# Counting edges into an adjacency matrix: a ring of five slots of two chunks in place of two of five, and groups written out

## The chip, the cores and the metric

The kernel runs on one core of one Trainium2 chip. The metric is the device time of one execution in microseconds, lower is better. A time given for a kernel is the median of its runs.

## The reference, cut to what matters

The program is one block of a graph network: a layer norm, a mixture of graph experts, an attention mixer and a small integer unit. Only the graph's sums matter here:

```python
edge_index = jnp.stack([src, dst])            # 40000 edges, dst sorted ascending
deg  = segment_sum(ones, dst, num_segments=1250)
aggr = segment_sum(h[src], dst, num_segments=1250) * inv_deg   # for every expert and layer
```

The kernel replaces the gather and the segment sum by a matrix product with the matrix of counts adj[src, dst], and the first stage makes that matrix from the edge lists. dst is drawn as 1250 u^2, so that low nodes have many edges and high ones few.

## The kernel before

**What is counted.** The 1250 nodes are 10 tiles of 125. The 40000 edges are 320 chunks of 125 edges, one edge on each partition. For each chunk there is `row_hot` (125 edges x 125, a one where the source's row in its tile is), made once for all chunks. The destinations are taken in 25 groups of 50 nodes; with the 10 source tiles a group has 500 columns (`GW`). For a chunk and a group, `key_hot` (125 edges x 500, bf16) has a one at the edge's place in the group, if it has one there. TensorE adds row_hot^T x key_hot over the group's chunks in one PSUM bank of five, and ScalarE copies the bank to `adjT`.

**Which chunks.** Since dst is sorted, a group needs only a stretch of chunks. VectorE works it out at run time and packs three numbers for each group into `ranges`: the first chunk, the number of rounds and the rounds of all groups before. A round is ten chunks (`ROUND_CHUNKS`). There are 43 rounds in these data: 7, 3, 3, 2, 2 for the first five groups, 2 each for the next six, 1 each for the last fourteen.

**The order of work.** Each engine takes its instructions in order. On VectorE `key_hots` (L325) reads the group's entry from `ranges` into registers (`decode`, L158), and loops over the rounds: for each half of the ring it waits on `slots_free` (L331) and makes five key_hot (L333). On TensorE `count_group` (L351) reads the entry too, waits on `banks_free`, opens the bank with a matmul of zeros (L355) and loops over the rounds: wait for `rows_ready` (L358 to L360), and for each half wait on `hots_ready` (L360) and five matmuls (L362), the last of which frees the half; a matmul of two zero columns (L365) closes the group. On ScalarE `keep_counts` (L204) copies a closed bank, and `group_keys` (L201) makes the next group's `group_key` for it, the key column shifted to the group, five groups ahead.

The first five groups are written out. Then VectorE normalises x and TensorE turns it (L338 to L348, L378 to L385). The other twenty groups run in a loop of four turns over five written-out groups, `Fori(1, GROUP_TURNS)` (L345, L386, ScalarE L234). In that loop the group's number is a register, so the address of the entry, the wait value of `banks_free` and ScalarE's places are worked out by register instructions. The count of rounds is known at run time alone, so the inner loop over rounds is a loop of the engine (L327, L356), and each round works out in registers which chunk it reads (one instruction ahead of each comparison and each matmul) and which value of the semaphore it waits for.

Of the kernel before, what the change touches and what calls it, by code (L numbers as in the profile page):

```python
# [17 lines left out]
BF16 = mybir.dt.bfloat16  # L18
I32 = mybir.dt.int32
ACT = mybir.ActivationFunctionType  # L20
ALU = mybir.AluOpType
# [5 lines left out]
P = N // T  # L27
# [7 lines left out]
CE = 125  # L35
NC = E // CE
CQ, CR = 4, NC // 4
DG = 50
NG = N // DG
GW = DG * T  # L40
ROUND = 1.5 * 2 ** 23
BANKS = 5
# [2 lines left out]
assert BANKS * DG == SPAN  # L45

HALF = 5
ROUND_CHUNKS = 2 * HALF
ROW_BLOCK_BITS = 4  # L50
ROW_BLOCK = 1 << ROW_BLOCK_BITS
ROW_BLOCKS_DVE = 10
# [49 lines left out]
def stage_index_and_count(nc, m, x, src, dst, xn_dram, adj_dram):  # L102

    LO, TURNS_LESS = (1 << LO_BITS) - 1, (1 << LOOP_BITS) - 1
    GROUP_TURNS = NG // BANKS
    ROW_BLOCKS = NC // ROW_BLOCK
    with ExitStack() as ctx:
        def sb(name, shape, dt=F32):
            return ctx.enter_context(nc.sbuf_tensor(name, shape, dt))
# [7 lines left out]
        row_hot = nc.alloc_sbuf_tensor_at("row_hot", [CE, NC, P], BF16, offset=m.at_parts)  # L117
# [24 lines left out]
        rng = sb("rng", [1, 6, NG])  # L142
        shift_i = sb("shift_i", [P, NG], I32)
        off_squared = sb("off_squared", [CE, 2, ROW_BLOCK, P], BF16)
        key_hot = sb("key_hot", [CE, 2, HALF, GW], BF16)
        group_key = sb("group_key", [CE, BANKS, NC])
        zeros = sb("zeros", [CE, GW], BF16)

# [6 lines left out]
        keys_ready, rows_ready, hots_ready, slots_free = sem("keys_ready"), sem("rows_ready"), sem("hots_ready"), sem("slots_free")  # L155
        group_counted, banks_free, zeroed = sem("group_counted"), sem("banks_free"), sem("zeroed")

        def decode(eng, g):  # L158
            entry = eng.value_load(m.ranges[0:1, bass.ds(g, 1)], min_val=0, max_val=(1 << 24) - 1)
            return entry & LO, ((entry >> LO_BITS) & TURNS_LESS) + 1, entry >> (LO_BITS + LOOP_BITS)  # L160

        def first_chunk(lo, j):
# [4 lines left out]
        with nc.Block() as block:  # L167
# [31 lines left out]
            @block.scalar  # L199
            def _(act):  # L200
                def group_keys(g, bank):  # L201
                    nc.scalar.activation(group_key[:, bank, :], m.keyT[:], ACT.Identity, bias=m.shift[0:CE, bass.ds(g, 1)]).then_inc(keys_ready, 1)

                def keep_counts(turn, bank):  # L204
                    act.wait_ge(group_counted, turn * BANKS + bank + 1)
                    act.wait_ge(group_counted, 1)
                    nc.scalar.activation(m.adjT[:, bass.ds(turn, 1), :, bank * DG:(bank + 1) * DG].rearrange("p o s d -> p (o s) d"),
                                         m.ps[0:P, bank, 0:GW].rearrange("p (d s) -> p s d", s=T),
                                         ACT.Copy).then_inc(banks_free, 1)

                act.sem_inc(banks_free, BANKS)
                act.sem_inc(rows_ready, ROW_BLOCKS_DVE)
                act.wait_ge(consts_made, 8)
                act.wait_ge(edges_copied, 1)
                for bank in range(BANKS):
                    group_keys(bank, bank)
                for n in range(ROW_BLOCKS_DVE, ROW_BLOCKS):
                    for c in range(ROW_BLOCK):
                        at = n * ROW_BLOCK + c
                        nc.scalar.activation(off_squared[:, n % 2, c, :], m.hot[0:CE, 0:P], ACT.Square, bias=m.src_rowT[:, at:at + 1], scale=-1.0)  # L220
                    act.drain()
                    nc.scalar.activation(row_hot[:, n * ROW_BLOCK:(n + 1) * ROW_BLOCK, :], off_squared[:, n % 2], ACT.Relu,
                                         bias=m.ones[0:CE, 0:1], scale=-1.0).then_inc(rows_ready, 1)
                for bank in range(BANKS):
                    keep_counts(0, bank)
                    group_keys(BANKS + bank, bank)
                act.wait_ge(var_ready, 1)
                nc.scalar.activation(std[:], mv[:, :, 1], ACT.Sqrt, bias=m.eps_col[0:P, :]).then_inc(std_made, 1)
                for t in range(T):
                    act.wait_ge(xn_turned, t + 1)  # L230
                    nc.scalar.activation(m.xnT[:, :, tile(t)],
                                         m.ps[:, 5 + t % 3, 0:D // 128 * P].rearrange("p (k n) -> p k n", k=K),
                                         ACT.Copy).then_inc(xnT_copied, 1)
                with act.Fori(1, GROUP_TURNS - 1) as turn:  # L234
                    for bank in range(BANKS):
                        keep_counts(turn, bank)
                        group_keys(turn * BANKS + (BANKS + bank), bank)
                for bank in range(BANKS):
                    keep_counts(GROUP_TURNS - 1, bank)

            @block.vector
            def _(vec):
# [59 lines left out]
                at, width = 1, 1  # L302
# [19 lines left out]
                                            ALU.is_equal)  # L322
                vec.drain()

                def key_hots(turn, bank):  # L325
                    lo, rounds, before = decode(vec, turn * BANKS + bank)
                    with vec.Fori(0, rounds) as j:  # L327
                        at = first_chunk(lo, j)
                        vec.wait_ge(keys_ready, turn * BANKS + bank + 1)
                        for half in range(2):  # L330
                            vec.wait_ge(slots_free, (before + j) * 2 + half + 1)  # L331
                            for b in range(HALF):
                                last = nc.vector.tensor_scalar(key_hot[:, half, b, :], m.hot[0:CE, :],  # L333
                                                               group_key[:, bank, bass.ds(at + half * HALF + b, 1)], None, ALU.is_equal)
                            last.then_inc(hots_ready, 1)

                for bank in range(BANKS):
                    key_hots(0, bank)  # L338
                for h in range(2):
                    vec.wait_ge(x_loaded[h], 32)  # L340
                emit_norm_stats(nc, vec, std_made, var_ready, 1, x_in, st, mv, rstd, std)
                for t in range(T):
                    nc.vector.tensor_scalar(m.xn[:, t, :], x_in[:, t, :], mv[:, t, 0:1], rstd[:, t:t + 1],
                                            ALU.subtract, ALU.mult).then_inc(xn_ready, 1)
                with vec.Fori(1, GROUP_TURNS) as turn:  # L345
                    for bank in range(BANKS):
                        key_hots(turn, bank)

            @block.tensor
            def _(pe):  # L350
                def count_group(turn, bank):  # L351
                    acc = m.ps[0:P, bank, 0:GW]
                    lo, rounds, before = decode(pe, turn * BANKS + bank)
                    pe.wait_ge(banks_free, turn * BANKS + bank + 1)
                    nc.tensor.matmul(acc, zeros[:, 0:P], zeros[:], start=True, stop=False)  # L355
                    with pe.Fori(0, rounds) as j:  # L356
                        at = first_chunk(lo, j)
                        pe.wait_ge(rows_ready, ((at + ROUND_CHUNKS - 1) >> ROW_BLOCK_BITS) + 1)  # L358
                        for half in range(2):
                            pe.wait_ge(hots_ready, (before + j) * 2 + half + 1)  # L360
                            for b in range(HALF):
                                last = nc.tensor.matmul(acc, row_hot[:, bass.ds(at + half * HALF + b, 1), :].rearrange("p o n -> p (o n)"),  # L362
                                                        key_hot[:, half, b, :], start=False, stop=False)
                            last.then_inc(slots_free, 1)
                    nc.tensor.matmul(acc[:, 0:2], zeros[:, 0:P], zeros[:, 0:2], start=False, stop=True).then_inc(group_counted, 1)  # L365

                pe.sem_inc(slots_free, 2)
                pe.wait_ge(consts_made, 8)
                pe.wait_ge(edge_cols_ready, 1)
                for n, a in enumerate((src_row, key)):  # L370
                    for q in range(CQ):
                        last = nc.tensor.transpose(m.ps[0:CE, 6 + n, q * CR:(q + 1) * CR], a[:, q, :], m.ident[0:CR, 0:CR])
                last.then_inc(edges_turned, 1)
                pe.wait_ge(zeroed, 1)
                pe.wait_ge(ranges_ready, 1)
                for bank in range(BANKS):
                    count_group(0, bank)
                for t in range(T):  # L378
                    pe.wait_ge(xn_ready, t + 1)
                    if t >= 3:  # L380
                        pe.wait_ge(xnT_copied, t - 2)
                    for k in range(K):
                        last = nc.tensor.transpose(m.ps[:, 5 + t % 3, k * P:(k + 1) * P], m.xn[:, t, k * 128:(k + 1) * 128],
                                                   m.ident[0:P, 0:P])
                    last.then_inc(xn_turned, 1)  # L385
                with pe.Fori(1, GROUP_TURNS) as turn:  # L386
                    for bank in range(BANKS):
                        count_group(turn, bank)

# [1861 lines left out]
```

## Time and profile before

| | us |
|---|---|
| median of 3 runs (2076.41 to 2086.34) | 2082.97 |
| the profiled execution | 2078.46 |
| its span, first to last instruction | 2076.6 |
| counting, groups 0 to 4, TensorE from 42.68 | until 99.61 |
| normalisation and turning of x | until 114.29 |
| counting, groups 5 to 10 (two rounds each) | until 158.11 |
| counting, groups 11 to 24 (one round each) | until 208.48 |

Times are read from the start of the span. The counting stage is the first of five; the next begins behind a barrier at about 209 us.
### The profile page before, as it was taken

The numbers are of one execution on the slowest core, as the hardware profiler recorded it, in microseconds if no ns is written. First come the engines' busy times: TensorE is split into PE (matmuls) and PEld (weight loads), VectorE is DVE, ScalarE is ACT, GpSimd is POOL, SyncE is SP. The second block draws the span as 40 slices with busy tenths as digits, with TensorE's granted clock in tenths as the row PEclk, the third lists the DMA queues.
The fourth block names the chain that finished last, engine by engine and source line by source line (L and its number), as shares of the span: only waits on it lengthen the run. The fifth ranks groups of instructions, "written<-read, shape, count | busy, mean of one in ns | idle before, by whom it ended". The sixth has DMA issues, their size and how long they took to land. (4 is left out here: it accounts for less than half of the span.)

```text
span 2076.6 us, 26808 instructions
## 1 busy us (share of the span) xinstructions
PE 1867.6 (90%) x9514; PEld 1507.0 (73%) x9515; DVE 893.1 (43%) x1804; ACT 632.9 (30%) x1170; POOL 581.7 (28%) x502
## 2 busy tenths in 40 slices
PE   2777897999999999996999988999998998899994
PEld 1344456888888878884779887788777898778883
DVE  8877721111111113654656545522275654562236
ACT  7722112111112121101554652222256365232210
POOL 0000214231414133311622102544454121064422
PEclk9999999999999999998999999999999999999997
DMA  2010502131412046723560200111137211011012
GB/s 59 1 50 0 161 0 87 56 131 40 146 40 106 36 172 230 196 96 107 144 199 26 91 21 0 41 41 41 59 79 190 99 54 59 1 41 41 23 53 65
DMA packets 76957, 160.11 MB, mean 77 GB/s; under 512 B 10128, under 2 KB 25162, under 8 KB 75218
## 3 DMA queue, kind: packets, MB, share of 16 engines
q1 hardware_dynamic: 76858, 158.80, 24.3%
q8 instruction: 61, 1.00, 0.2%
q14 instruction: 38, 0.31, 0.1%
HBM read 103.24 MB, written 55.53 MB: 76 GB/s over the span
## 5 line engine op out<-in xcount | busy, mean ns | idle before, releaser
L578 PE MATMUL ps<-yT,wslot 128*128 128x500 f32 (+1 forms) x576 | 207.3, 360 | 8.2 <-ACT qpT L1603 4.9
L580 PE MATMUL ps<-yT,wslot 128*128 128x500 f32 (+1 forms) x576 | 205.8, 357 | 0.0
L579 PE MATMUL ps<-yT,wslot 128*128 128x500 f32 (+1 forms) x576 | 205.7, 357 | 0.0
L828 PE MATMUL ps<-g,adj 125*128 125x512 f32 (+1 forms) x800 | 187.9, 397 | 3.5 <-issue 3.5
L828 PEld LDWEIGHTS ps<-g,adj 125*128 125x128 f32 (+1 forms) x800 | 151.3, 189 | 40.0 <-issue 3.9
L1954 POOL TENSOR_TENSOR wslot<-mix_landing,wslot 128x512 fp32r<-128x512 f32 x96 | 127.0, 1353 | 181.8 <-ACT wslot L1540 181.8
L1959 POOL TENSOR_TENSOR hidT<-qpT,hidT 128x500 fp32r<-128x500 f32 (+1 forms) x96 | 103.2, 1079 | 213.7 <-DVE hidT L1744 213.7
L1603 ACT ACTIVATE qpT<-ps,all_cols 128x500 f32<-128x500 f32 (+1 forms) x96 | 58.1, 610 | 313.7 <-PE ps L580 267.7
L362 PE MATMUL ps<-key_hot,row_hot 125*125 125x500 bf16 x430 | 105.6, 385 | 46.6 <-DVE key_hot L333 36.1
L578 PE MATMUL ps<-parts,w 128*128 128x500 f32 (+1 forms) x384 | 136.3, 355 | 6.1 <-DVE bl L947 6.1
L579 PE MATMUL ps<-parts,w 128*128 128x500 f32 (+1 forms) x384 | 136.1, 354 | 0.0
L580 PE MATMUL ps<-parts,w 128*128 128x500 f32 (+1 forms) x384 | 136.1, 354 | 0.0
L333 DVE TENSOR_SCALAR key_hot<-hot,group_key 125x500 bf16<-125x500 f16 x430 | 115.5, 344 | 39.9 <-PE ps L362 37.0
L578 PEld LDWEIGHTS ps<-yT,wslot 128*128 128x128 f32 x576 | 110.7, 192 | 25.8 <-ACT qpT L1603 5.3
L578 PE MATMUL ps<-wslot,hidT 128*128 128x512 f32 (+1 forms) x320 | 128.0, 400 | 0.0
L579 PE MATMUL ps<-wslot,hidT 128*128 128x512 f32 (+1 forms) x320 | 127.4, 398 | 0.0
L580 PE MATMUL ps<-wslot,hidT 128*128 128x512 f32 (+1 forms) x320 | 127.2, 397 | 0.0
L580 PE MATMUL ps<-w,hT 128*128 128x512 f32 (+1 forms) x320 | 126.4, 395 | 0.0
L578 PE MATMUL ps<-w,hT 128*128 128x512 f32 (+1 forms) x320 | 126.2, 394 | 0.0
L579 PE MATMUL ps<-w,hT 128*128 128x512 f32 (+1 forms) x320 | 126.1, 394 | 0.0
L362 PEld LDWEIGHTS ps<-key_hot,row_hot 125*125 x430 | 58.4, 136 | 90.1 <-issue 71.8
L579 PEld LDWEIGHTS ps<-yT,wslot 128*128 128x128 f32 x576 | 111.0, 193 | 15.3
(275 smaller groups left out, 3635.3 us busy)
## 6 DMA issues: line engine op xcount, KB each, us to landing
mix_landing<-in_L_mix_W SPq DMA_DIRECT2D x16, 1024.0 KB, 5.1
qk_dram<-qk_parts SPq DMA_DIRECT2D x128, 125.0 KB, 2.4
g_dram<-staged SPq DMA_DIRECT2D x40, 256.0 KB, 2.0
u_dram<-staged SPq DMA_DIRECT2D x40, 256.0 KB, 2.0
g_in<-g_dram SPq DMA_DIRECT2D x40, 256.0 KB, 3.6
u_in<-u_dram SPq DMA_DIRECT2D x40, 256.0 KB, 2.7
k_stack<-qk_dram SPq DMA_DIRECT2D x8, 1250.0 KB
q_stack<-qk_dram SPq DMA_DIRECT2D x8, 1250.0 KB
```

The lines of the kernel that those rows point to most:

```text
L333: last = nc.vector.tensor_scalar(key_hot[:, half, b, :], m.hot[0:CE, :], group_key[:, bank, bass.ds(at + half * HALF + b, 1)], None, ALU.i ...
L362: last = nc.tensor.matmul(acc, row_hot[:, bass.ds(at + half * HALF + b, 1), :].rearrange("p o n -> p (o n)"), key_hot[:, half, b, :], star ...
L578: nc.tensor.matmul(out, lhs_high, rhs_high, start=first, stop=False)
L579: nc.tensor.matmul(out, lhs_high, rhs_low, start=False, stop=False)
L580: return nc.tensor.matmul(out, lhs_low, rhs_high, start=False, stop=last)
L828: last = nc.tensor.matmul(m.ps[0:counts.shape[1], t % 2, :], counts if exact else counts.bitcast(F32), part if exact else part.bitcast(F32 ...
L1603: nc.scalar.activation(tmp[:, n % 2, 0:cn], m.ps[:, 4 + n % 4, 0:cn], ACT.Gelu, bias=b1_col(i, b * K + f))\
L1954: last = pool.tensor_tensor(slots[SLOT[n]][:, 1, k], landing[:, k], slots[SLOT[n]][:, 0, k].bitcast(F32), ALU.subtract)
L1959: pool.tensor_tensor(dst, tmp[:, n % 2, 0:width], high.bitcast(F32), ALU.subtract).then_inc(low_ready, 1)
```

## The change

The ring `key_hot` holds the same ten chunks, now as five slots of two chunks (`SLOTS`, `SLOT_CHUNKS`) in place of two halves of five. `slots_free` and `hots_ready` are counted, and waited for, per slot: five waits in a round on each engine in place of two. The loops over turns go: all 25 groups are written out on VectorE, TensorE and ScalarE, with the group's number a constant. The inner loops over rounds stay. On VectorE and TensorE the entry of the following group is read ahead of the loop of a group, and TensorE opens the following group's bank there too (`open_bank`).

```diff
-HALF = 5
-ROUND_CHUNKS = 2 * HALF
+SLOTS, SLOT_CHUNKS = 5, 2
+ROUND_CHUNKS = SLOTS * SLOT_CHUNKS
...
-        key_hot = sb("key_hot", [CE, 2, HALF, GW], BF16)
+        key_hot = sb("key_hot", [CE, SLOTS, SLOT_CHUNKS, GW], BF16)
...
-            entry = eng.value_load(m.ranges[0:1, bass.ds(g, 1)], min_val=0, max_val=(1 << 24) - 1)
+            entry = eng.value_load(m.ranges[0:1, g:g + 1], min_val=0, max_val=(1 << 24) - 1)
...
-                with act.Fori(1, GROUP_TURNS - 1) as turn:
+                for turn in range(1, GROUP_TURNS):
                     for bank in range(BANKS):
                         keep_counts(turn, bank)
-                        group_keys(turn * BANKS + (BANKS + bank), bank)
-                for bank in range(BANKS):
-                    keep_counts(GROUP_TURNS - 1, bank)
+                        if turn + 1 < GROUP_TURNS:
+                            group_keys(turn * BANKS + (BANKS + bank), bank)
...
-                def key_hots(turn, bank):
-                    lo, rounds, before = decode(vec, turn * BANKS + bank)
+                def key_hots(g, entry):
+                    lo, rounds, before = entry
+                    bank = g % BANKS
                     with vec.Fori(0, rounds) as j:
                         at = first_chunk(lo, j)
-                        vec.wait_ge(keys_ready, turn * BANKS + bank + 1)
-                        for half in range(2):
-                            vec.wait_ge(slots_free, (before + j) * 2 + half + 1)
-                            for b in range(HALF):
-                                last = nc.vector.tensor_scalar(key_hot[:, half, b, :], m.hot[0:CE, :],
-                                                               group_key[:, bank, bass.ds(at + half * HALF + b, 1)], None, ALU.is_equal)
+                        vec.wait_ge(keys_ready, g + 1)
+                        for s in range(SLOTS):
+                            vec.wait_ge(slots_free, (before + j) * SLOTS + s + 1)
+                            for b in range(SLOT_CHUNKS):
+                                last = nc.vector.tensor_scalar(key_hot[:, s, b, :], m.hot[0:CE, :],
+                                                               group_key[:, bank, bass.ds(at + s * SLOT_CHUNKS + b, 1)], None, ALU.is_equal)
                             last.then_inc(hots_ready, 1)
 
-                for bank in range(BANKS):
-                    key_hots(0, bank)
+                entry = decode(vec, 0)
+                for g in range(BANKS):
+                    following = decode(vec, g + 1)
+                    key_hots(g, entry)
+                    entry = following
...
-                with vec.Fori(1, GROUP_TURNS) as turn:
-                    for bank in range(BANKS):
-                        key_hots(turn, bank)
+                for g in range(BANKS, NG):
+                    following = decode(vec, g + 1) if g + 1 < NG else None
+                    key_hots(g, entry)
+                    entry = following
...
-                def count_group(turn, bank):
-                    acc = m.ps[0:P, bank, 0:GW]
-                    lo, rounds, before = decode(pe, turn * BANKS + bank)
-                    pe.wait_ge(banks_free, turn * BANKS + bank + 1)
-                    nc.tensor.matmul(acc, zeros[:, 0:P], zeros[:], start=True, stop=False)
+                def open_bank(g):
+                    pe.wait_ge(banks_free, g + 1)
+                    nc.tensor.matmul(m.ps[0:P, g % BANKS, 0:GW], zeros[:, 0:P], zeros[:], start=True, stop=False)
+
+                def count_group(g, entry):
+                    acc = m.ps[0:P, g % BANKS, 0:GW]
+                    lo, rounds, before = entry
                     with pe.Fori(0, rounds) as j:
                         at = first_chunk(lo, j)
                         pe.wait_ge(rows_ready, ((at + ROUND_CHUNKS - 1) >> ROW_BLOCK_BITS) + 1)
-                        for half in range(2):
-                            pe.wait_ge(hots_ready, (before + j) * 2 + half + 1)
-                            for b in range(HALF):
+                        for s in range(SLOTS):
+                            pe.wait_ge(hots_ready, (before + j) * SLOTS + s + 1)
+                            for b in range(SLOT_CHUNKS):
...
-                for bank in range(BANKS):
-                    count_group(0, bank)
+                entry = decode(pe, 0)
+                open_bank(0)
+                for g in range(BANKS):
+                    following = decode(pe, g + 1)
+                    open_bank(g + 1)
+                    count_group(g, entry)
+                    entry = following
...
-                with pe.Fori(1, GROUP_TURNS) as turn:
-                    for bank in range(BANKS):
-                        count_group(turn, bank)
+                for g in range(BANKS, NG):
+                    if g + 1 < NG:
+                        following = decode(pe, g + 1)
+                        open_bank(g + 1)
+                    count_group(g, entry)
+                    entry = following
```

## Rows read from the trace of the kernel before

**Rows 1.** The page's first line.
```profile
span 2076.6 us, 26808 instructions
```
**Rows 2.** Groups by line, 40 to 210 us: shapes, count | busy, mean | idle before, releasers.
```profile
L333 DVE TENSOR_SCALAR key_hot<-hot,group_key 125x500 bf16<-125x500 f16 x430 | 115.5, 344 | 39.9 <-PE ps L362 37.0 <-issue 1.9 <-ACT group_key L202 1.0
L362 PE MATMUL ps<-key_hot,row_hot 125*125 125x500 bf16 x430 | 105.6, 385 | 46.6 <-DVE key_hot L333 36.1 <-issue 8.9 <-ACT row_hot L222 1.0
```
**Rows 3.** Order of time, PE, first stretch: start, duration, instructions [idle before, releaser].
```profile
42.68 5.46 PE L362 MATMUL ps<-key_hot,row_hot 125*125 125x500 bf16 x15 [22.99 <-DVE key_hot L333]
...
59.70 2.54 PE L362 MATMUL ps<-key_hot,row_hot 125*125 125x500 bf16 x10 [0.59 <-DVE key_hot L333]
62.84 2.53 PE L362 MATMUL ps<-key_hot,row_hot 125*125 125x500 bf16 x10 [0.60 <-DVE key_hot L333]
...
66.67 2.33 PE L362 MATMUL ps<-key_hot,row_hot 125*125 125x500 bf16 x10 [0.42 <-issue]
...
99.61 0.16 PE L365 MATMUL ps<-zeros 125*125 125x2 bf16 x1
```
**Rows 4.** Order of time, PE, second stretch.
```profile
114.29 0.42 PE L355 MATMUL ps<-zeros 125*125 125x500 bf16 x1 [0.96 <-issue]
...
158.11 0.42 PE L355 MATMUL ps<-zeros 125*125 125x500 bf16 x1 [0.64 <-issue]
...
161.63 0.42 PE L355 MATMUL ps<-zeros 125*125 125x500 bf16 x1 [0.36 <-issue]
...
191.09 0.42 PE L355 MATMUL ps<-zeros 125*125 125x500 bf16 x1 [0.78 <-ACT adjT L207]
...
205.45 0.42 PE L355 MATMUL ps<-zeros 125*125 125x500 bf16 x1 [0.44 <-issue]
...
208.48 0.16 PE L365 MATMUL ps<-zeros 125*125 125x2 bf16 x1
```
**Rows 5.** Order of time, DVE, first stretch.
```profile
61.28 2.68 DVE L333 TENSOR_SCALAR key_hot<-hot,group_key 125x500 bf16<-125x500 f16 x10 [0.46 <-PE ps L362]
...
85.25 2.68 DVE L333 TENSOR_SCALAR key_hot<-hot,group_key 125x500 bf16<-125x500 f16 x10 [1.04 <-ACT group_key L202]
```
**Rows 6.** PE's queue, 186.8 to 193.3, by line: count, ns min/median/max, first to last start.
```profile
L362 PEldq FUSED_REGOPS  x10: 51/55/65, 187.9 to 189.2; - x10
L356 PEldq FUSED_REGOPS  x1: 63/63/63, 189.4 to 189.4; - x1
L356 PEldq ALU_OP  x2: 36/36/36, 189.5 to 189.6; - x2
L159 PEldq TENSOR_LOAD <-ranges x1: 307/307/307, 190.3 to 190.3; - x1
L362 PEldq FUSED_REGOPS  x10: 51/55/65, 191.9 to 193.2; - x10
```
**Rows 7.** PE's queue between two rounds of group 0, 61.4 to 62.9.
```profile
L356 PEldq FUSED_REGOPS  x1: 59/59/59, 61.5 to 61.5; - x1
L362 PEldq FUSED_REGOPS  x2: 56/60/65, 62.7 to 62.9; - x2
```
**Rows 8.** DVE's queue, 85.0 to 88.1 and 189.0 to 191.1.
```profile
L333 DVEq FUSED_REGOPS  x10: 57/57/151, 85.0 to 86.4; - x10
L331 DVEq FUSED_REGOPS  x1: 172/172/172, 87.3 to 87.3; - x1
...
L331 DVEq FUSED_REGOPS  x1: 193/193/193, 189.2 to 189.2; - x1
L333 DVEq ALU_OP  x1: 45/45/45, 189.4 to 189.4; - x1
L333 DVEq FUSED_REGOPS  x10: 57/57/129, 189.5 to 190.9; - x10
```
**Rows 9.** Order of time, ACT: the first copy of a bank.
```profile
83.14 0.57 ACT L207 ACTIVATE adjT<-ps 125x500 f32<-125x500 f32 x1
```
**Rows 10.** DVE's queue, 118 to 121, the read of an entry.
```profile
L159 DVEq TENSOR_LOAD <-ranges x1: 1101/1101/1101, 118.6 to 118.6; - x1
```
**Rows 11.** DMA of all queues, 158 to 209 us.
```profile
DMA packets 0, 0.00 MB, mean 0 GB/s; under 512 B 0, under 2 KB 0, under 8 KB 0
```

More of the change, by code:

```diff
@@ L201, in group_keys @@
                 def group_keys(g, bank):
-                    nc.scalar.activation(group_key[:, bank, :], m.keyT[:], ACT.Identity, bias=m.shift[0:CE, bass.ds(g, 1)]).then_inc(keys_ready, 1)
+                    nc.scalar.activation(group_key[:, bank, :], m.keyT[:], ACT.Identity, bias=m.shift[0:CE, g:g + 1]).then_inc(keys_ready, 1)
                 def keep_counts(turn, bank):
@@ L206, in keep_counts @@
                     act.wait_ge(group_counted, 1)
-                    nc.scalar.activation(m.adjT[:, bass.ds(turn, 1), :, bank * DG:(bank + 1) * DG].rearrange("p o s d -> p (o s) d"),
+                    nc.scalar.activation(m.adjT[:, turn, :, bank * DG:(bank + 1) * DG],
                                          m.ps[0:P, bank, 0:GW].rearrange("p (d s) -> p s d", s=T),
@@ L358, in count_group @@
                         pe.wait_ge(rows_ready, ((at + ROUND_CHUNKS - 1) >> ROW_BLOCK_BITS) + 1)
-                        for half in range(2):
-                            pe.wait_ge(hots_ready, (before + j) * 2 + half + 1)
-                            for b in range(HALF):
-                                last = nc.tensor.matmul(acc, row_hot[:, bass.ds(at + half * HALF + b, 1), :].rearrange("p o n -> p (o n)"),
-                                                        key_hot[:, half, b, :], start=False, stop=False)
+                        for s in range(SLOTS):
+                            pe.wait_ge(hots_ready, (before + j) * SLOTS + s + 1)
+                            for b in range(SLOT_CHUNKS):
+                                last = nc.tensor.matmul(acc, row_hot[:, bass.ds(at + s * SLOT_CHUNKS + b, 1), :].rearrange("p o n -> p (o n)"),
+                                                        key_hot[:, s, b, :], start=False, stop=False)
                             last.then_inc(slots_free, 1)
                     nc.tensor.matmul(acc[:, 0:2], zeros[:, 0:P], zeros[:, 0:2], start=False, stop=True).then_inc(group_counted, 1)
-                pe.sem_inc(slots_free, 2)
+                pe.sem_inc(slots_free, SLOTS)
                 pe.wait_ge(consts_made, 8)
```

## The prediction, made before the change was run

> **What bounds the kernel now.** I read the page first. The program spans 2076.6 us [rows 1], the profiled execution took 2078.46 us and the median of the three runs shown is 2082.97 us, so sums made against this execution are carried to the median by adding 4.5 us. The change touches only the counting stage, whose end holds up everything behind it (the next stage starts with a barrier), so a microsecond won there is a microsecond of the whole.
>
> The groups by line say that VectorE's 430 key_hot comparisons idle 39.9 us, mostly on TensorE, and TensorE's 430 counting matmuls idle 46.6 us, mostly on VectorE (23.0 us of it is the start) [rows 2]. That looks like a ring that is too short. It is true of only a part of the stage, which the order of time shows. The 43 rounds of ten chunks fall on 25 groups as 7, 3, 3, 2, 2 (first stretch, 42.68 to 99.61), then, after the normalisation, six groups of 2 and fourteen of 1 (114.29 to 208.48) [rows 3, 4].
>
> Inside a group the ring is the limit. Rounds start 3.14 us apart on TensorE (59.70, 62.84), VectorE has 2.68 us of work in one and waits 0.46 us for TensorE, TensorE 2.53 us and waits 0.60 us for VectorE [rows 3, 5]. The two wait for each other in turn: half filled, half read, half filled again.
>
> In groups of one round nobody waits for a key_hot. The opening matmul of 205.45 follows that of 191.09 by four periods of 3.59 us, and the idle time ahead of it is called "issue" [rows 4]. The register instructions of TensorE's own queue fill that period without a hole: ten address computations 187.9 to 189.2, the loop's end from 189.4 and its arithmetic at 189.5 and 189.6, the next range read at 190.3, the next ten from 191.9 [rows 6]. TensorE's sequencer, which takes its instructions in order, is the bound there, at 3.59 us for some 2.5 us of matmuls. At every fifth group the turn loop adds some 0.4 us (the opening at 191.09 comes after 0.78 us of idle time, that of 205.45 after 0.44), so the mean is (205.45 - 161.63)/12 = 3.65 us [rows 4].
>
> **The change part by part.** So the change must be priced in sequencer time, and three questions decide: what a round costs once the ring no longer limits it, what the three more waits of a round cost, and what writing the groups out saves.
>
> *The ring.* Slots of two chunks give VectorE a slot back after about 0.6 (two comparisons) + 0.6 (two matmuls) + two handovers, under 2 us, while it comes round to that slot only after five slots, 5 x 2 x 0.26 = 2.6 us. The mutual wait goes. What is late next is the slower of the two sequencers. TensorE: from the first address to the loop's end 187.9 to 189.4, 1.5 us [rows 6]; from the loop's end to the first address of the next round 61.5 to 62.7, 1.2 us [rows 7]; together 2.7 us. VectorE: 85.0 to 87.3 and 189.2 to 189.5, 2.3 + 0.3 = 2.6 us [rows 8].
>
> *Three more waits a round, on each engine.* A wait on a register value needs its own arithmetic instruction ahead of it, as now at each half. Two such on TensorE start 0.1 us apart and last 36 ns [rows 6]. I take 0.1, 0.3 us a round: TensorE 2.95 us (the sums above read to finer than a tenth), VectorE 2.9 us. TensorE bounds narrowly, VectorE's comparisons (2.6 us) do not. Bounds for one wait: 0.036 us, its own duration, and 0.2 us, the step from VectorE's heavier register instruction at 189.2 to the next line at 189.4 [rows 8]. Below nothing is excluded, since an instruction is added. 0.1 is nearest because it is the same instruction on the same engine.
>
> *Groups written out.* The range's address needs no register arithmetic any more, nor the wait on banks_free: two instructions of TensorE a group less, 0.2 us, and the turn loop's 0.4 us every fifth group goes, 0.1 us a group on average.
>
> *Range and bank ahead.* The decode and the opening matmul move in front of the loop of the group before, on the same in-order queue. Nothing runs beside them that did not before, so moving costs and saves nothing, with one exception: the first two decodes and openings fall into TensorE's idle time ahead of its first counting matmul at 42.68 [rows 3], and the last group has none to do for a successor, so one of the 20 of the second stretch goes from the path, about 0.7 us. What queues behind the moved steps: on TensorE the group's own matmuls (the next bank is free by then, its last user being four groups back, except bank 0 for the sixth group, which ScalarE begins to empty at 83.14 [rows 9]; TensorE asks for it before the fifth group's rounds, near 90 by the sum below), on VectorE the first comparisons, which start some 0.7 us later for the second range read (an estimate from the read of 0.31 us at 190.3 and its arithmetic [rows 6]), made up by the first handover after two comparisons in place of five (3 x 0.26 us). ScalarE's copies use fixed places now; ScalarE waits for TensorE anyway. No DMA and no other queue moves.
>
> *The sum.* First stretch: now 99.61 - 42.68 = 56.93 us. After: 12 rounds inside groups x 2.95 + 4 group changes x 3.65 + 2.4 for the last round = 52.4, and 0.4 because TensorE at first follows VectorE's pace: 52.8, a gain of 4.1. (A change of group costs 3.83 now, 62.84 to 66.67 [rows 3].) Two-round groups: now (158.11 - 114.29)/6 = 7.30 [rows 4], after 2.95 + 3.65 = 6.60; six of them, gain 4.2. One-round groups: 3.65 now, 3.65 + 0.3 - 0.2 - 0.1 = 3.65 after; fourteen of them, gain 0. The last decode: gain 0.7. Code: ten written bodies become 25. VectorE now shows two stalls that look like the passage to new code: 1.04 us ahead of 85.25, put down to a group_key of ScalarE that was written long before [rows 5], and a range read of 1.10 us [rows 10] where TensorE's took 0.31 [rows 6]; some three more of about 0.5 us are mostly covered by the ring's five slots, and I charge 0.6. Gain 4.1 + 4.2 + 0 + 0.7 - 0.6 = 8.4 us. Predicted: 2078.5 - 8.4 = 2070.1 in the measure of the profiled execution, **2074.5 us** as a median, 0.4% faster. What 0.1 us less or more on each of the 129 added waits means is 12.9 us, more than the whole gain, so this term sets the range: at 0.036 us the gain is 16.7 us (2066), at 0.2 us it is a loss of 4.5 us (2087.5).
>
> The jump back of the turn loop passes over five written bodies. The code stayed loaded: no DMA packet at all moved between 158 and 209 us [rows 11], though two such jumps lie there. By the Trainium skill (Runtime: NRT & Kernel Launch, Instruction fetch mechanics) prefetch is sequential and a taken branch to code outside the two loaded pages waits for a fetch; by that rule writing out would save a fetch a turn on top of the 0.4 us, and the trace disagrees for a loop of this size.
>
> **The rivals.**
>
> *The sequencers get out of the way* (what the words of the change suggest). If reading ahead hid the decode and the opening, and address work ran beside queued matmuls, VectorE's comparisons alone would bound: 43 x 2.6 us + 25 x 0.4 us = 122 us in place of 56.9 + 94.2 = 151.1, a gain of 29: 2054 us. For it: the idle totals of [rows 2]. Against it: the hole-free register instructions of [rows 6].
>
> *Cheap waits*: 0.036 us each, 2066 us, if the added arithmetic falls into moments when the sequencer waits anyway. That can be so in groups of several rounds, hardly in the fourteen of one.
>
> *The ring was not worth its waits* (the change doesn't do what it says): 0.2 us a wait, 2087.5 us. For it: every hot wait that does block costs a wake-up, and VectorE's pace of 2.9 us is so close to TensorE's that TensorE may block at many slots.
>
> *Slower: code that is not there yet.* If each written body met its code cold, at the 0.8 us that the slow range read took over a usual one [rows 6, 10], 25 bodies on the bound engine cost 20 us: 2094.5 us. It decides from 0.75 us a body upward. Against it: five bodies in a row are written out already ahead of 99.61 and VectorE shows one such stall in them (85.25) [rows 5]. By the skill's same section a taken branch whose target isn't loaded waits for a fetch; the 18 returns of the inner loops are taken branches, which points to this side where a body lies across pages.
>
> **How the numbers follow.** Forecast 0.50, its own range 2069 to 2080; sequencers out of the way 0.08; cheap waits 0.15; dear waits 0.19; cold code 0.08. A measurement of this kernel tells about 0.5% (10.4 us, the three runs lie 9.9 us apart) from no change. Faster by more than that (below 2072.6) are the first rival, cheap waits and 0.1 of the forecast's lower end: 0.33. Slower (above 2093.4): cold code, 0.08. Within: 0.59. The range leaves out the first rival, cold code and a little of both wait rivals' ends: 2063 to 2087.
>
> **What would show it.** The changed profile should have rounds inside a group at about 2.95 us on TensorE with no wait of VectorE for a slot; one-round groups still at 3.6 to 3.7 us with idle time called "issue" and register instructions without a hole; the first stretch near 53 us and the second near 89; opening matmuls ahead of the previous group's counting. One-round groups clearly under 3.4 us, or rounds at 2.6, would say that the sequencer was not the bound; idle time of TensorE before key_hot in one-round groups, or long range reads, that VectorE or the code is. It is wrong too if the stages behind give the gain back.

## The result

The changed kernel takes 2073.59 us (median of 5 runs, 2070.38 to 2074.94) against 2080.42 of the kernel before in the same series (2076.41 to 2086.34): ratio 0.9961 [0.9947, 0.9975]. Its profiled execution took 2074.94 us, 3.5 less than that of before. A second series gave 0.9976 [0.9964, 0.9987]. Both gains lie inside the 0.5% that the prediction called no change, but both intervals leave out 1.

The page's first line and the groups by line of the changed kernel, 40 to 202 us, answer to [rows 1, 2]:

```profile
span 2073.1 us, 26937 instructions
```
```profile
L333 DVE TENSOR_SCALAR key_hot<-hot,group_key 125x500 bf16<-125x500 f16 x430 | 115.4, 347 | 32.5 <-PE ps L368 29.9 <-issue 2.5
L368 PE MATMUL ps<-key_hot,row_hot 125*125 125x500 bf16 x430 | 102.2, 384 | 43.7 <-DVE key_hot L333 40.9 <-issue 2.4 <-ACT row_hot L222 0.4
```

By these totals almost nothing has changed: the two engines still idle 32.5 and 43.7 us, mostly on each other. The order of time on TensorE shows what has, beside [rows 3, 4]:

```profile
42.57 6.17 PE L368 MATMUL ps<-key_hot,row_hot 125*125 125x500 bf16 x20 [22.18 <-DVE key_hot L333]
...
55.20 2.33 PE L368 MATMUL ps<-key_hot,row_hot 125*125 125x500 bf16 x10 [0.64 <-DVE key_hot L333]
58.16 2.33 PE L368 MATMUL ps<-key_hot,row_hot 125*125 125x500 bf16 x10 [0.63 <-DVE key_hot L333]
61.13 2.33 PE L368 MATMUL ps<-key_hot,row_hot 125*125 125x500 bf16 x10 [0.64 <-DVE key_hot L333]
63.30 0.17 PE L371 MATMUL ps<-zeros 125*125 125x2 bf16 x1
63.95 0.42 PE L357 MATMUL ps<-zeros 125*125 125x500 bf16 x1 [0.48 <-issue]
64.78 2.33 PE L368 MATMUL ps<-key_hot,row_hot 125*125 125x500 bf16 x10 [0.41 <-DVE key_hot L333]
...
95.95 0.16 PE L371 MATMUL ps<-zeros 125*125 125x2 bf16 x1
...
187.41 0.42 PE L357 MATMUL ps<-zeros 125*125 125x500 bf16 x1 [0.47 <-issue]
...
191.02 0.42 PE L357 MATMUL ps<-zeros 125*125 125x500 bf16 x1 [0.46 <-issue]
...
198.68 2.33 PE L368 MATMUL ps<-key_hot,row_hot 125*125 125x500 bf16 x10 [0.64 <-DVE key_hot L333]
200.84 0.16 PE L371 MATMUL ps<-zeros 125*125 125x2 bf16 x1
```

Rounds inside a group start 2.96 us apart (55.20, 58.16, 61.13) in place of 3.14. One-round groups still take about 3.6 (187.41, 191.02). The stage ends at 200.84 in place of 208.48: 7.6 us earlier. But this profiled execution is only 3.5 us shorter. Matmul against matmul, the changed kernel stays 7.0 us ahead of before until 850 us and is 2.4 ahead at 908. The experts' stage gave 4.6 us back. It begins where VectorE waits for the first u_in (a term of its sum that lies in DRAM) of a burst of transfers. The row of before, and under it that of the changed kernel (order of time, VectorE):

```profile
853.27 0.75 DVE L975 SCALAR_TENSOR_TENSOR o_gnn<-ps,inv_col,u_in 125x512 f32<-125x512 f32 x1 [5.58 <-DMA u_in<-u_dram]
```
```profile
849.30 0.75 DVE L989 SCALAR_TENSOR_TENSOR o_gnn<-ps,inv_col,u_in 125x512 f32<-125x512 f32 x1 [8.62 <-DMA u_in<-u_dram]
```

That is 3.0 us more of waiting. TensorE idles 3.09 us with it, until 850.1, and from 851.7 to 855.1 us its granted clock is 0.50, 1.2 in place of 2.4 GHz, which before doesn't show there. The stretch 851.7 to 855.1 us of before, then of the changed kernel (busy times and counts of PE, PEld, DVE, ACT and POOL, the granted clock, the DMA share and GB/s):

```profile
851.70:855.10 3.40, 3.34 (x15) 2.41 (x14) 1.66 (x3) 0.63 (x1) 0.18 (x1) 1.00 1.06 262
```
```profile
851.70:855.10 3.40, 3.40 (x10) 2.63 (x9) 3.31 (x3) 0.63 (x1) 2.16 (x2) 0.51 0.83 237
```

TensorE starts 10 matmuls there in place of 15. Half the speed for 3.4 us is 1.7 us (an estimate), which with the longer wait makes up the 4.6.

### The profile page after: what moved, and what is told of

Read it like the earlier page. It is cut to its first block and busy times, and to the rows that moved or that the text cites. A ratio compares the mean times of both kernels' runs of the same rounds, so it can differ in the third digit from the quotient of the medians.

```text
span 2073.1 us, 26937 instructions
## 1 busy us (share of the span) xinstructions
PE 1866.3 (90%) x9514; PEld 1507.5 (73%) x9514; DVE 894.6 (43%) x1803; ACT 632.1 (30%) x1170; POOL 581.2 (28%) x502
## 5 line engine op out<-in xcount | busy, mean ns | idle before, releaser
L368 PE MATMUL ps<-key_hot,row_hot 125*125 125x500 bf16 x430 | 102.2, 384 | 43.7 <-DVE key_hot L333 40.9
L333 DVE TENSOR_SCALAR key_hot<-hot,group_key 125x500 bf16<-125x500 f16 x430 | 115.4, 347 | 32.5 <-PE ps L368 29.9
L592 PEld LDWEIGHTS ps<-yT,wslot 128*128 128x128 f32 x576 | 110.6, 192 | 25.8 <-ACT qpT L1617 5.4
L593 PEld LDWEIGHTS ps<-yT,wslot 128*128 128x128 f32 x576 | 110.9, 193 | 15.2
L594 PEld LDWEIGHTS ps<-yT,wslot 128*128 128x128 f32 x576 | 110.6, 192 | 15.3
```

The source lines that it names most:

```text
L333: last = nc.vector.tensor_scalar(key_hot[:, s, b, :], m.hot[0:CE, :], group_key[:, bank, bass.ds(at + s * SLOT_CHUNKS + b, 1)], None, ALU. ...
L368: last = nc.tensor.matmul(acc, row_hot[:, bass.ds(at + s * SLOT_CHUNKS + b, 1), :].rearrange("p o n -> p (o n)"), key_hot[:, s, b, :], sta ...
L592: nc.tensor.matmul(out, lhs_high, rhs_high, start=first, stop=False)
L593: nc.tensor.matmul(out, lhs_high, rhs_low, start=False, stop=False)
L594: return nc.tensor.matmul(out, lhs_low, rhs_high, start=False, stop=last)
```

## The experiments

The stage figures below are worked out from TensorE's order of time. A stretch runs from its first counting matmul to its last closing matmul; a two-round or one-round group is the mean distance of first counting matmuls (groups 5 to 10, and 11 to 22). Ratios are to the kernel before.

| kernel | first stretch | second | two-round | one-round | ratio |
|---|---|---|---|---|---|
| before | 56.9 | 93.4 | 7.30 | 3.65 | |
| changed | 53.4 | 89.8 | 6.73 | 3.69 | 0.9961 [0.9947, 0.9975] |
| changed, again | 53.1 | 89.9 | 6.73 | 3.69 | 0.9976 [0.9964, 0.9987] |
| ring alone | 53.7 | 94.6 | 6.97 | 3.89 | 1.0018 [1.0007, 1.0029] |
| written out alone | 57.3 | 90.2 | 7.06 | 3.51 | 1.0026 [1.0012, 1.004] |
| written out, ahead, old ring | 57.1 | 90.2 | 7.08 | 3.51 | 1.0027 [1.0016, 1.0039] |
| before, code moved by 30 | 56.9 | 93.7 | 7.36 | 3.64 | 1.0025 [1.0011, 1.0039] |
| old ring, moved by 77 | 57.3 | 91.8 | 7.37 | 3.50 | 0.9976 [0.9964, 0.9987] |
| ring alone, moved by 226 | 53.6 | 94.6 | 6.97 | 3.89 | 0.9971 [0.9961, 0.9981] |
| changed, moved by 32 | 53.5 | 89.3 | 6.65 | 3.69 | 1.0005 [0.9997, 1.0014] |
| changed, rows awaited once | 53.8 | 84.6 | 6.36 | 3.46 | 0.9936 [0.9924, 0.9948] |
| the same, three slots | 52.8 | 82.9 | 6.43 | 3.28 | 0.9918 [0.9899, 0.9937] |

**The parts by themselves.** Four kernels: the ring alone, on before; the groups written out alone; written out with range and bank ahead and the old ring; and the changed kernel again. The third is the changed kernel with one line edited:

```diff
-SLOTS, SLOT_CHUNKS = 5, 2
+SLOTS, SLOT_CHUNKS = 2, 5
```

> The kernel before with nothing but the ring changed: five slots of two chunks; turn loop, decode and opening as before. Sequencer theory (TensorE's queue of register instructions is the bound, an added wait costs it 0.1 us): rounds inside a group 2.96 us as in the changed kernel (3.14 before), one-round groups 3.65 + 0.3 = 3.95 us, first stretch 53.4 us, second stretch 94.2 - 6 x 0.18 + 20 x 0.3 - 6 x 0.4 (less waiting at group changes) = about 97; in all about level with before, 0 to 2 us faster. Rival (the hand-over of the ring is the limit everywhere, so more slots help everywhere): one-round groups 3.3 us or less and 8 us or more faster than before.

> Groups written out alone: the ring of two halves of five, decode and opening at the head of their own group as before. Sequencer theory: rounds inside a group 3.14 us as before, one-round groups 3.65 - 0.26 = 3.4 us, second stretch about 90, first stretch 56.9 as before; 3.5 to 4.5 us faster than before. Rival (written-out code is code that isn't there yet, or the turn loop cost nothing): one-round groups 3.6 us or more, no gain.

> The changed kernel with two slots of five in place of five of two: written out, decode and opening ahead. Sequencer theory: reading and opening ahead are the same instructions on the same queue, so it differs from the written-out kernel by the last decode alone, 0.7 us; one-round groups 3.4 us; second stretch 89 to 90; 4 to 5 us faster than before and so 3 to 4 slower than the change. Rival (the decode and opening are hidden when they stand ahead): one-round groups 2.7 to 3.0 us, 6 to 10 us faster than the written-out kernel.

> The changed kernel a second time. The counting stage ends at 200.8 us as in its first profile (7.6 us earlier than before); in that profile only 3.5 us of it are left at the end of the span, the rest is lost between 838 and 990 us. If that loss is chance of the clock's granted stretches, this profile shows other stretches at half clock there and another remainder, and the ratio over five rounds is near 0.9965; if it is a consequence of the change, the same stretches at half clock near 851 and 961 us come again and the ratio is near 0.998.

The sequencer theory says that the register instructions of TensorE's queue set the pace. The stage mostly did as it has it: the ring shortens rounds inside groups and costs 0.24 us in a one-round group (3.65 to 3.89); writing out gives 0.14 back, where 0.26 was expected. Reading and opening ahead changes nothing in a typical one-round group (3.51 with and without). All three parts end the stage earlier than before does, and yet all three programs are slower, by 0.2 to 0.3%. So the totals were missed, and something behind the stage had to explain it. All three fetch code on TensorE's queue and idle 5.4 to 5.8 us near 870 us, where before does neither. In two of them the profile puts this idle time down to POOL's g, but in the ring alone a branch of TensorE's own queue starts at 866.9, takes 4.87 us and so ends just ahead of the matmul at 871.94. The changed kernel's second profile again has the longer wait and the half clock (from 851.3 us), so what it gives back near 850 us is no chance of one execution.

**Where the code stands.** A later loop of TensorE's, over the experts (L834 of before), holds 2 x 2 x 200 matmuls with a weight load each, 1600 instructions and more; a packet of TensorE's instruction queue (q8 in the DMA views) brings 16 KB, after every 256 instructions on average (44 gaps of the mixer's stage, 1013.6 to 2026.4). Such 256 instructions are called a page here. By the instructions that still follow each packet, a count good to a few instructions, the later code of the ring alone stands some 30 instructions further on in these pages than before's (three more slot waits in ten written bodies), that of both old-ring kernels some 77 back, and that of the changed kernel within a few of before's. The placement theory says that this place decides what the later loop costs. Waits long satisfied, in time that TensorE idles ahead of the counting, move all later code; two of them make one instruction:

```diff
                 last.then_inc(edges_turned, 1)
+                for _ in range(60):
+                    pe.wait_ge(edge_cols_ready, 1)
                 pe.wait_ge(zeroed, 1)
```

> The kernel before, with 30 more instructions on TensorE (waits that are long satisfied) put behind the eight transposes of the edge columns, where TensorE is idle until 42.6 us: nothing of the counting changes, but all later TensorE code stands 30 instructions further on, as it does in the run of the ring alone, whose bodies are 30 instructions longer. Placement theory: the counting stage is that of the kernel before to 0.5 us (last close 165.8 us behind the first matmul), and yet the run loses 5 to 6 us between 850 and 880 us, with at least three more instruction packets on TensorE's queue there than before's one and an idle time of 5 to 6 us ahead of the adjacency matmuls; time 2085 to 2086, ratio 1.002 to 1.0035. Rival, the loss of the ring alone came from its rounds, its clock or the DMA burst: no packet more, ratio 1.000 to within 0.0015.

> The run of the old ring with written-out groups and the openings ahead, plus 77 instructions on TensorE in the same idle time, so that the later TensorE code stands at the same place in its pages of 256 instructions as in the kernel before (three pages on). Placement theory: the stage as in that run (57.1 and 90.2 us, one-round groups 3.5 us), and the loss of 5 to 6 us at 850 to 880 us gone with its packets; time 2078 to 2080, ratio 0.9985 to 0.9997. Rival, written-out groups cost it elsewhere: 1.0027 again.

> The changed kernel with 32 more instructions in TensorE's idle time ahead of the stage, so that its later code stands 30 instructions further on in its pages than that of the kernel before. Placement theory: stage as in the changed kernel (53.4 and 89.8 us, to 0.5), three or more instruction packets on TensorE's queue at 855 to 885 us and 5 to 6 us lost there; time 2079 to 2081.5, ratio 0.9993 to 1.0005: the whole gain gone. Rival, written-out groups are indifferent to it: 0.996 to 0.9976 as before.

> The run of the ring alone with 226 more instructions in TensorE's idle time (24 us by 0.106 us each in the run of the old ring moved by 77, which ends before 42 us), so that with its own 30 the later code stands one whole page of 256 on, as in the kernel before. Placement theory: stage as in the ring alone (53.7 and 94.6 us), the packets at 864 to 886 us and the 5 to 6 us gone; time 2076 to 2079, ratio 0.9975 to 0.9990, so that the ring alone is a gain. Rival, the ring costs it elsewhere: 1.0018 again.

The placement theory held in all four in direction and in the place of the loss, though several sizes lay outside what was expected (the old ring moved by 77 came to 0.9976 for 0.9985 to 0.9997). Before, moved by 30, loses 0.25% with an unchanged stage; the changed kernel, moved by 32, loses its whole gain; the two slow parts, moved to where before stands, become faster than before. The counting's own code moves too, which changed the old ring's second stretch (91.8 us in place of 90.2). Well placed, the ring alone can't be told from the whole change by the ratio (0.9971 against 0.9961 and 0.9976), though its stage ends 3.9 us later. The loop's return and the branch into the expert's half (`pe.If`, four executions) show what is lost; count and ns min/median/max, in before and in before moved by 30:

```profile
L834 PEldq COMPARE_BRANCH  x1: 230/230/230, 864.1 to 864.1; - x1
...
L838 PEldq COMPARE_BRANCH  x4: 202/1850/3549, 769.6 to 910.6; - x4
```
```profile
L836 PEldq COMPARE_BRANCH  x1: 3587/3587/3587, 865.2 to 865.2; - x1
...
L840 PEldq COMPARE_BRANCH  x4: 3387/3640/5867, 769.4 to 919.3; - x4
```

In before, the return takes 0.23 us, and of the four branches two take 0.2 us and two 3.5, the loop's first pass; in the moved one the return takes 3.6 and the second pass pays again, up to 5.9 us. The DMA view, 850 to 985 us, has no packet of TensorE's instruction queue in before; here are those of the moved kernel, and then TensorE's order of time in the moved before, the moved changed kernel and the moved ring alone:

```profile
q8 instruction: 9, 0.15, 0.5%
```
```profile
875.08 25.22 PE L830 MATMUL ps<-g,adj 125*128 125x512 f32 x100 [5.65 <-issue]
```
```profile
869.05 31.25 PE L844 MATMUL ps<-g,adj 125*128 125x512 f32 x127 [5.92 <-issue]
```
```profile
852.95 47.44 PE L830 MATMUL ps<-g,adj 125*128 125x512 f32 x203 [1.33 <-DVE o_gnn L977]
```

The first two idle near 870 us for want of instructions; the ring alone, well placed, runs through. This is what the Trainium skill (Runtime: NRT & Kernel Launch, Instruction fetch mechanics) says of a taken branch to code that isn't loaded: execution waits for the fetch. The trace agrees with that, and not with its window of two pages: this loop of over six pages takes its second pass in before without one fetch on TensorE's queue, and pays for fetches there when 30 instructions shift its borders.

Matmul against matmul, each badly placed kernel falls 7.6 to 8.1 us behind its well placed partner between 860 and 880 us. That is some 2 us more than the idle time. In the moved before the granted clock was 0.50 from 871.8 to 878.6 us, which is from within the idle time to 3.5 us past it; before had 1.00 there.

**The bound of the stage.** Half of the columns left out:

> The changed kernel with only the first 250 of the 500 columns of each chunk compared and multiplied (half of the counts are left out), all instructions and waits as they are. Sequencer theory: a round goes by the instructions that the two sequencers hand out, so one-round groups stay at 3.6 us (3.4 to 3.7), in-group rounds at 2.9 (2.7 to 3.0), the stage at 53 and 88 to 90 us. Rival, the data paths set the pace (500 columns of matmul, 0.21 us, and 500 of compare, 0.26 us a chunk): in-group rounds fall to 2.0 to 2.4 us, one-round groups to 2.8 or less, and the stage to under 45 and 72 us.

TensorE's order of time in that kernel:

```profile
48.97 2.34 PE L368 MATMUL ps<-key_hot,row_hot 125*125 125x250 bf16 x10 [0.60 <-DVE key_hot L333]
51.91 2.34 PE L368 MATMUL ps<-key_hot,row_hot 125*125 125x250 bf16 x10 [0.60 <-DVE key_hot L333]
54.87 2.34 PE L368 MATMUL ps<-key_hot,row_hot 125*125 125x250 bf16 x10 [0.62 <-DVE key_hot L333]
```

Rounds of 2.94 to 2.96 us with half the columns, stretches of 52.6 and 89.3 us: the pace is that of the changed kernel. For VectorE this is an answer. Its ten comparisons fall from 2.68 to 2.04 us, and it waits longer for TensorE, 0.92 us a round in place of 0.27. The changed kernel, and under it the half columns (order of time, VectorE):

```profile
56.15 2.68 DVE L333 TENSOR_SCALAR key_hot<-hot,group_key 125x500 bf16<-125x500 f16 x10 [0.27 <-PE ps L368]
```
```profile
55.85 2.04 DVE L333 TENSOR_SCALAR key_hot<-hot,group_key 125x250 bf16<-125x250 f16 x10 [0.92 <-PE ps L368]
```

For TensorE it is none: its ten matmuls take 2.34 us, as with all columns (2.33), and this run had the lower clock. The granted clock of the second stretch (114 to 198 us) was 0.50, 1.2 GHz, in place of 1.00. In the first stretch the view says 1.00, but the weight loads took 199 ns there, as in the second (200) and not as in the changed kernel (135), and its matmuls start 0.21 us apart in both stretches, so the first most likely ran at 1.2 GHz too. Half the columns at half the clock left TensorE's data path as busy as ever. That it doesn't set the pace by itself is shown by instructions added, above, and taken out, below: in before and in the ring alone the ten matmuls of a one-round group take 2.33 us, and still the three more waits lengthen the group by 0.24 us. Half the columns at 2.4 GHz were not measured.

**Fewer instructions.** If the sequencer is the bound, instructions taken out must pay. The wait for row blocks leaves the rounds of the second stretch (two register instructions a round), and then the ring gets three slots of 4, 3 and 3. Waits in idle time keep the later code of both where the changed kernel has it:

```diff
-pe.wait_ge(rows_ready, ((at + ROUND_CHUNKS - 1) >> ROW_BLOCK_BITS) + 1)
+if g < BANKS:
+    pe.wait_ge(rows_ready, ((at + ROUND_CHUNKS - 1) >> ROW_BLOCK_BITS) + 1)
...
+pe.wait_ge(rows_ready, ROW_BLOCKS)          # ahead of group BANKS
```

> The changed kernel with TensorE's wait for the row blocks taken once ahead of the second stretch (and 40 instructions in its idle time, to keep the later code where it stands), the ring of five as it is. Sequencer theory: a register move and an address operation of 0.2 us less in each of the 26 rounds of the second stretch, 0.2 to 0.25 us a round: one-round groups 3.38 to 3.45 us, two-round groups 6.3 to 6.4, the first stretch unchanged at 53.4, the second 84 to 85; time 2069 to 2071, ratio 0.9935 to 0.9955. Rival, VectorE's compares and handovers set the pace of single rounds: one-round groups stay at 3.6 and the ratio at 0.996 to 0.9976.

> The changed kernel with three slots of 4, 3 and 3 chunks, TensorE's wait for the row blocks (four instructions a round) taken once ahead of the second stretch in place of in every round of it, and 90 instructions in TensorE's idle time so that later code stands in its pages as in the changed kernel. Sequencer theory: two waits and two handovers less in each round take 0.2 us, the row wait another 0.25 us in the second stretch: first stretch 50 to 51 us, second 79 to 83, one-round groups 3.15 to 3.3, stage end at 187 to 191 us (200.8 in the changed kernel). If the later stages take nothing more back than from the changed kernel: 2062 to 2065 us, ratio 0.991 to 0.993. Rival, the burst of transfers at 830 to 850 us ends when it ends and an earlier start waits it out: the offset shrinks there by more than the 4.6 us that the changed kernel lost, 2068 to 2072, ratio 0.994 to 0.996.

TensorE's order of time in a two-round group of the changed kernel, and then with the rows awaited once:

```profile
138.27 2.32 PE L368 MATMUL ps<-key_hot,row_hot 125*125 125x500 bf16 x10 [0.41 <-DVE key_hot L333]
141.20 2.33 PE L368 MATMUL ps<-key_hot,row_hot 125*125 125x500 bf16 x10 [0.61 <-DVE key_hot L333]
```
```profile
136.38 2.33 PE L369 MATMUL ps<-key_hot,row_hot 125*125 125x500 bf16 x10 [0.19 <-issue]
139.08 2.33 PE L369 MATMUL ps<-key_hot,row_hot 125*125 125x500 bf16 x10 [0.38 <-DVE key_hot L333]
...
155.16 0.42 PE L357 MATMUL ps<-zeros 125*125 125x500 bf16 x1 [0.47 <-issue]
155.82 2.33 PE L369 MATMUL ps<-key_hot,row_hot 125*125 125x500 bf16 x10 [0.23 <-issue]
...
158.57 0.42 PE L357 MATMUL ps<-zeros 125*125 125x500 bf16 x1 [0.42 <-issue]
```

VectorE's work is the same, and yet the second round of a group follows 2.70 us behind the first in place of 2.93, the typical one-round group falls from 3.6 to 3.4 us (155.16, 158.57), and the second stretch falls by 5.2 us, in the range expected. So TensorE's instructions set the pace inside groups as well. Three slots gave less than expected: 0.18 us more in a one-round group, but rounds inside groups alternate between 2.8 and 3.1 us, the first stretch took 52.8 in place of 50 to 51, and the stage ended at 194.8 in place of 187 to 191. VectorE waits 0.35 to 0.40 us in such a round in place of 0.27; that the engines wait for each other again with slots of four is likely, but not shown. At 2065.5 us (2063.36 to 2069.66) it is faster than before and the changed kernel; against the rows awaited once (2067.49 us) its interval overlaps, so the three slots' own worth is not shown.

**What before does by itself.** The 4.6 us given back could have been a lucky first profile of before, so it was profiled again, unchanged:

> The kernel before, profiled a second time. In its first profile the wait for the first u_in between 838 and 854 us was 5.6 us; in all later profiles of other kernels whose TensorE code stands well it was 8.4 to 8.9, whenever their counting stage ended. Theory that the first profile caught the burst of transfers on a good day: 8 to 9 us here too, the span 3 us or more longer at 2079 to 2081 us, and so what the changed kernel seemed to give back there was largely not its own. Rival, the burst answers to where the stage ends: 5.6 us and 2076 to 2077 us again. Ratio 1.000 to within 0.0015 by both.

```profile
853.12 0.75 DVE L975 SCALAR_TENSOR_TENSOR o_gnn<-ps,inv_col,u_in 125x512 f32<-125x512 f32 x1 [5.77 <-DMA u_in<-u_dram]
```

It was not luck there: 5.77 us again, and 8.87 in the changed kernel's second profile. The span was 3.1 us longer for another reason. Windows of 1205 to 1225 us, first profile and second (columns as in the windows above):

```profile
1205.00:1225.00 20.00, 16.76 (x138) 15.33 (x137) 9.11 (x22) 9.70 (x21) 3.27 (x3) 1.00 0.16 53
```
```profile
1205.00:1225.00 20.00, 17.15 (x101) 16.31 (x101) 6.62 (x16) 7.14 (x15) 2.40 (x2) 0.66 0.17 53
```

At 0.66 (a mean of the two levels, 1.2 and 2.4 GHz, over the stretch) TensorE got through 101 matmuls in place of 138; the second run fell 4.8 us behind the first from 1189 to 1223 us, and won part of that back later; what took the clock down is not shown. What lengthens the wait for u_in from 5.7 to 8.4 to 8.9 us in the well placed kernels with written groups (6.9 in the well placed ring alone) stays open. When the stage ends doesn't decide it: the old ring moved by 77 ends it at 206.9 and waits 8.4.

## Why the prediction was right, and where not

*The bound*, TensorE's sequencer: shown, by the instructions added (the ring alone) and taken out (the rows awaited once). The half columns exclude only VectorE's comparisons. The groups by line alone, with their 36 us of mutual waiting, would have said something else.

*Rounds inside a group*: 2.95 forecast, 2.96 measured. That VectorE would not wait for a slot was wrong: it still waits 0.27 us a round, which costs nothing while TensorE is the slower.

*The price of a wait*: 0.1 us forecast. The ring alone gives 0.24 / 3 = 0.08; with the groups written out, (3.69 - 3.51) / 3 = 0.06. Writing out saved 0.14 in a one-round group in place of 0.3. The two misses cancel, which is luck: 3.65 forecast, 3.69 measured.

*The sum*: first stretch 3.5 us gained (forecast 4.1), two-round groups 6 x 0.57 = 3.4 (4.2), twelve one-round groups -0.5 (0), the last group without a successor 0.7 (0.7), start and normalisation 0.5 (0). Together 7.6, against 8.4 that had 0.6 taken off for code. The groups behind a page's border were slower (up to 3.87 us) with packets on both instruction queues, so that charge was due:

```profile
q8 instruction: 3, 0.05, 0.4%
q14 instruction: 4, 0.03, 0.2%
```

That is the DMA view of the changed kernel, 152 to 202 us, where before had none [rows 11].

*The step that failed*: "a microsecond won there is a microsecond of the whole". Of 7.6 us the profiled execution kept 3.5, so 2070.1 in its measure was 4.8 too low. What came in its place is 3.0 us more of waiting for u_in and a stretch at 1.2 GHz behind it. By the medians of the two series the change kept 6.8 and 5.0 us. That the median came out 0.9 us from the forecast is luck in part: the 4.8 us were made up by the 4.5 us added for the way to a median, which the changed kernel didn't need. The kernel before ran at 2080 to 2081 in later series, and the changed kernel's profiled execution lay above its median, not below.

*Cold code* was priced only inside the counting, where it stayed small. The mechanism decides elsewhere: the length of the counting's code moves the borders of pages under a loop 650 us later, for 5.4 to 5.9 us of idle time there, 7.6 to 8.1 us of TensorE's progress, and 5 to 11 us in the totals (0.25 to 0.5% between pairs of the table). The change escaped it by standing within a few instructions of where before stands; no step of the prediction looked at that, so this too was luck. What the prediction took from the turn loop, that its code stays loaded across the jump back, tells little of such a loop: a turn holds some 250 TensorE instructions (worked out from the trace), less than one page, and the experts' loop holds over six.

*The other rivals*: sequencers out of the way, and 0.2 us a wait, are out by the rounds and the groups above. So is 0.036 us a wait as a whole, though the measured 0.06 to 0.08 lies between it and the forecast's 0.1.

## What to carry to other kernels

When engines wait for each other in short steps, count the instructions of each sequencer's queue before lengthening the ring: here two of a round's instructions, taken out, were worth about as much as the whole change. When a stage's code grows, look at the branches of every later loop of that engine; a branch that goes from 0.2 to 3.5 us or more in the same pass is a matter of placement, and a few idle instructions tell it from the edit's own worth. Judge the parts of a change at the same placement: unmoved, each part here looked like a loss; moved, the ring alone was worth 0.3%. Read the granted clock of an experiment that leaves work out, too: half the columns at half the clock tell nothing of TensorE's data path.

## What the runs showed of the hardware that was not expected

A loop of over 1600 TensorE instructions can be kept or refetched depending on 30 instructions: the branches of its second pass, with the return to it, take 0.2 us, or 3.6 to 5.9. An instruction of two long satisfied waits took 0.106 us of TensorE's queue. Counting at a granted clock of 0.50 with half the columns kept the pace of 1.00 with all of them: ten matmuls took 2.34 us and 2.33.
